# Order of the first products of a chunk, and of the summing matmuls, in the first graph loop of a GNN + mixture-of-experts kernel

## What was changed

For every chunk but the first, S(0) and S(1) are issued in steps 40 and 41 of the chunk ahead; the load of `ymov` for a chunk is issued in the middle of the chunk ahead instead of at the chunk's own head. From chunk 3 on the sums are issued at steps 10, 18, 26, 34 and 42, for two groups of four blocks each, with all `add_abs` first and the `add_cols` behind them (the last `add_abs` of the chunk last), instead of at steps 6, 10, ..., 42 for one group.

```diff
+def sums_at(k, s):
+
+    if k < 3:
+        return [s // GROUPS - 1] if s >= 6 and s % GROUPS == 2 else []
+    return [s // GROUPS - 2, s // GROUPS - 1] if s >= 2 * GROUPS and s % (2 * GROUPS) == 2 else []
...
         for k in range(CH):
-            if k:
-                load_ymov(k, k % 2)
             for l in range(0 if k else 4, LOADS):
+                if l == 5 and k + 1 < CH:
+                    load_ymov(k + 1, (k + 1) % 2)
                 load_next(2 if k and l in PAIRS[k] else 1)
...
+        def product_s(k, s):
+
+            if s == 0:
+                wait(pe, ymov_landed, 64 * (k + 1))
+            if k == 0 and s % Y_BLOCKS == 0:
+                pe.wait_ge(y_split, s // Y_BLOCKS + 1)
+            wait(pe, m_made, k * NB + s - 1)
+            pe.matmul(sbank[s % 2][:, 0:width(k)], ysta[:, s * P:(s + 1) * P], ymov[:, k % 2, 0:width(k)],
+                      start=True, stop=True).then_inc(s_made, 1)
+
         def a_iteration(k, agg, mid, run_ffn):
             S, n = SA, width(k)
             for s in range(STEPS):
-                if agg and s < NB:
-                    if s == 0:
-                        wait(pe, ymov_landed, 64 * (k + 1))
-                    if k == 0 and s % Y_BLOCKS == 0:
-                        pe.wait_ge(y_split, s // Y_BLOCKS + 1)
-                    wait(pe, m_made, k * NB + s - 1)
-                    pe.matmul(sbank[s % 2][:, 0:n], ysta[:, s * P:(s + 1) * P], ymov[:, k % 2, 0:n],
-                              start=True, stop=True).then_inc(s_made, 1)
+                if agg and (s < 2 and k == 0 or 2 <= s < NB):
+                    product_s(k, s)
+                if agg and NB <= s < NB + 2 and k + 1 < CH:
+                    product_s(k + 1, s - NB)
...
-                if agg and s >= 6 and s % GROUPS == 2:
-                    l = s // GROUPS - 1
-                    if l < LOADS - 1:
-                        add_abs(k, l)
-                    if l in PAIRS[k] and l != k:
-                        add_cols(k, l)
-                    if l == LOADS - 1:
-                        add_abs(k, l)
+                if agg:
+                    sums = sums_at(k, s)
+                    for l in sums:
+                        if l < LOADS - 1:
+                            add_abs(k, l)
+                    for l in sums:
+                        if l in PAIRS[k] and l != k:
+                            add_cols(k, l)
+                    if LOADS - 1 in sums:
+                        add_abs(k, LOADS - 1)
```

## The computation

```python
# x = x + _L0_gnn_ref(_layernorm(x), adj, h0, y)
adj_y = A * (y @ y.T)                      # 5000 x 5000, y one-hot of 16 classes
row_l1 = max(sum(abs(adj_y), axis=1), EPS)
adj_y = adj_y / row_l1
support = adj_y @ input
return (1.0 - AL) * support + AL * h0
# beside it, for the second graph layer: sum_j adj[i, j] * adj[j, i] for each row i
```

## Baseline

| | |
|---|---|
| time before, median of 3 runs | 1467.83 us (1463.45 to 1467.91) |
| the profiled execution's own time | 1466.82 us |
| its span | 1465.1 us |
| TensorE matmul busy | 1336.2 us (91%) |
| VectorE busy | 928.2 us (63%) |
| ScalarE busy | 654.5 us (45%) |
| GpSimd busy | 450.7 us (31%) |
| S products, L724 | 400, mean 636 ns |
| xn x m products, L740 | 800, mean 587 ns |
| `add_abs` products, L788 | 800, mean 601 ns |
| stretch of 377 to 437 us, one chunk | TensorE 59.48, VectorE 44.06, ScalarE 25.00 us busy; transfers 319 GB/s |

### Its profile

How to read it: one execution, slowest core, us unless ns; L and a number is a source line. 1 busy time by engine, 2 the same in 40 slices (tenths; PEclk the granted TensorE clock), 3 DMA queues, 4 the chain that set the end, 5 groups by cost and what they waited for, 6 DMA issues and landing times.

```text
span 1465.1 us, 20665 instructions
## 1 busy us (share of the span) xinstructions
PE 1336.2 (91%) x6536; PEld 815.5 (56%) x6536; DVE 928.2 (63%) x2670; ACT 654.5 (45%) x1108; POOL 450.7 (31%) x450
## 2 busy tenths in 40 slices
PE   4999899999999999999989999999999999999840
PEld 2444344454545444444878888566666666766520
DVE  6866767777686867777532222867776787762223
ACT  3445334444444434344444444565555555544310
POOL 2102020202020202022375554302322332367772
PEclk9999999999999999999999999999999999999985
DMA  9698888879797969798568552788887888746535
GB/s 313 231 366 304 311 304 315 296 297 333 257 342 264 341 227 353 244 323 275 176 205 296 183 191 78 288 294 319 310 317 278 317 316 290 231 133 182 143 93 215
DMA packets 117373, 386.38 MB, mean 264 GB/s; under 512 B 20113, under 2 KB 49587, under 8 KB 87824
## 3 DMA queue, kind: packets, MB, share of 16 engines
q1 hardware_dynamic: 77296, 327.32, 63.6%
q10 hardware_dynamic: 27136, 33.93, 6.7%
q0 software_dynamic: 12832, 23.81, 4.6%
HBM read 332.80 MB, written 57.41 MB: 266 GB/s over the span
## 4 chain that ended last, share of the span: by engine, by line
PE 55%; DVE 11%; issue 10%; POOL 7%; ACT 2%; DMA 2%; POOLq 0%; DVEq 0%; SPq 0%; ACTq 0%
PE agg L740 16%; PE d L844 6%; PE s L724 5%; POOL y_scratch L1805 5%; PE d L788 4%; DVE adj_over_wb L383 3%; PE d L678 2%; PE d L798 2%; POOL rows_scratch L1796 2%; PE u L911 2%; PE u L829 2%; PE agg L911 1%; PE agg L916 1%; PE misc L653 1%; PE u L831 1%
## 5 line engine op out<-in xcount | busy, mean ns | idle before, releaser
L740 PE MATMUL agg<-m,xn 128*128 128x512 f32 (+1 forms) x800 | 400.9, 587 | 0.0
L1063 ACT ACTIVATE mabs<-m 128x512 f32<-128x512 f32 (+1 forms) x400 | 243.8, 619 | 303.8 <-DVE m L1559 300.6
L1559 DVE TENSOR_TENSOR m<-s,ring 128x512 f32<-128x512 f32 (+1 forms) x400 | 268.2, 675 | 165.3 <-PE s L724 123.0
L724 PE MATMUL s<-ymov,ysta 128*128 128x512 f32 (+1 forms) x400 | 252.8, 636 | 30.5 <-DVE m L1559 16.7
L1796 POOL DMA_INDIRECT rows_scratch<-xrow,idx x160 | 170.9, 1068 | 296.0 <-DVE xrow L1304 105.2
L740 PEld LDWEIGHTS agg<-m,xn 128*128 128x128 f32 x800 | 152.7, 191 | 68.9 <-issue 46.7
L1805 POOL DMA_INDIRECT y_scratch<-yo,ids x164 | 161.0, 982 | 92.2 <-issue 57.3
L724 PEld LDWEIGHTS s<-ymov,ysta 128*128 128x128 f32 x400 | 75.8, 191 | 175.7 <-issue 94.4
L383 DVE TENSOR_TENSOR adj_over_wb<-ring,adj_over_wb 128x512 fp32r<-128x512 f32 (+1 forms) x216 | 138.9, 673 | 34.7 <-ACT adj_over_wb L1163 32.0
L1782 POOL TENSOR_TENSOR rstd<-vareps,mhalf 128x4 f32<-128x4 f32 x30 | 37.9, 1262 | 387.4 <-DVE vareps L1216 387.4
L1163 ACT CAST adj_over_wb<-ring 128x512 fp32r<-128x512 f32 (+1 forms) x216 | 125.8, 607 | 52.4 <-PE agg L918 26.1
(11 more groups left out here) (257 smaller groups left out, 2098.1 us busy)
## 6 DMA issues: line engine op xcount, KB each, us to landing
ring<-in_adj_in SPq DMA_DIRECT2D x180, 1024.0 KB, 5.8
ring<-in_adj_out SPq DMA_DIRECT2D x30, 1024.0 KB, 9.2
wb<-blob_scratch SPq DMA_DIRECT2D x27, 834.0 KB, 4.5
rows_scratch<-yo ACTq DMA_DIRECT2D x81, 260.0 KB, 4.8
stage<-in_adj_out SPq DMA_DIRECT2D x19, 1024.0 KB, 9.3
ring<-in_adj_in SPq DMA_DIRECT2D x20, 784.0 KB, 5.2
xt<-rows_scratch SPq DMA_DIRECT2D x54, 260.0 KB, 3.8
wbz<-blob_scratch SPq DMA_DIRECT2D x27, 193.0 KB, 3.1
```

What stands on the lines that cost most here:

```text
L724: pe.matmul(sbank[s % 2][:, 0:n], ysta[:, s * P:(s + 1) * P], ymov[:, k % 2, 0:n], start=True, stop=True).then_inc(s_made, 1)
L740: pe.matmul(abank[:, 0:n], xn[:, b, :], m[:, b % M_BUFS, 0:n], start=b == 0, stop=b == NB - 1).then_inc(S["agg_blocks"], 1)
L1063: act.activation(mabs[:, b % ABS_BUFS, 0:width(k)], m[:, b % M_BUFS, 0:width(k)], ACT.Abs).then_inc(abs_made, 1)
L1559: dve.tensor_tensor(m[:, s % M_BUFS, 0:width(k)], sbank[s % 2][:, 0:width(k)], slot_part(LOAD_AT[k, l, False][0], s % LB, width(k)), ALU.m ...
```

## Forecast, written ahead of the run

The prediction took TensorE's own stream to bound loop 1, until VectorE or the transfers catch up. From 1467.8 us it took 6.5 (heads) and 11 (bursts) and added 4 (new waits): about 1454 us, 8 in 10 between 1446 and 1464.

## Measured

Faster: a run takes 1.2% less time than it did.

The changed kernel takes 1451.46 us (median of 10 runs, 1448.13 to 1454.28) against 1468.77 us for the kernel before beside it (10 runs, 1463.45 to 1472.3): a ratio of 0.988, 95% interval 0.9863 to 0.9896, some 17.5 us less. The profiled execution has a span of 1447.3 us against 1465.1.

The account below looks back on a forecast made before the run.

Parts of the forecast that it names:

- the chunk heads: At each chunk's head, S(2) waits for m(0), begun only after S(0): 0.75 us at nine boundaries, about 6.5 us saved.
- fewer bursts of sums: Seven chunks have five bursts less each; entering and leaving the narrow 32-column products costs about 0.3 us: 11 us saved.
- taken back by VectorE: In eight-step stretches VectorE falls back about 1 us, with the router's work on top: some 4 us for new waits.
- The bound: In loop 1 TensorE is the bound, waiting almost only for VectorE's m: 12.8 us in 12 waits.
- The danger named: VectorE falls behind in eight-step stretches, 0.7 us in each of 35, transfers late: 1474 us; chance of slower 0.06.
- the one long wait of 4.6 us in the loop: TensorE's early wait for m in loop 1, 4.6 us, left out of the saving counted from the other 11 waits.

## Looking back

### Why the prediction was right, and what it missed

The forecast was 1454 us, between 1446 and 1464, from three terms: 6.5 us for the chunk heads, 11 us for fewer bursts of sums, 4 us taken back by VectorE. (A burst is a run of summing matmuls with 32 output rows between the plain ones of 128.) Measured was 1451.46 us. Direction, size and range held.

The main cause is that TensorE, which sets the length of the first loop, lost less time in it: the loop ends 20.1 us sooner. By one trace of each kernel, 7.7 us of this are the heads: 0.8 to 0.9 us at each from chunk 3's on, 0.4 at chunk 2's, and 1.2 up to chunk 1, where the start of the kernel scatters too. 5.2 are a load that the forecast did not price (chunk 2 became 6.08 us shorter, its share of the heads, 0.88, taken off). The remaining 7.2 are the sums, net. Some 2.3 us were lost again behind the loop. That the total came within 3 us of the forecast is in part luck: an unpriced gain and an unforeseen loss met.

**The bound, right.** The forecast had TensorE's own stream set the length of the loop. In chunks 3 to 8 it does. With the head alone changed (the first two S products and the load of `ymov` early, sums as before), chunks 3, 4, 6 and 7 shrank from 70 or 71 us by 0.87 to 0.91; with the sums alone, chunks 6 to 8 shrank by 1.7; with both, by 2.5 to 2.6. The parts add up within 0.1 us a chunk. In chunks 2 and 9 other things count, as told below.

**The chunk heads, right, a little too small.** The forecast took 0.75 us at each of nine heads, because S(2) waited for an m that was begun only after S(0). With only the two products moved, each of chunks 3, 4, 6, 7 was 0.86 to 0.89 us shorter and the kernel took 1460.44 us against 1466.26 (ratio 0.9955). The recorded waits at the heads are smaller, 0.60 or 0.61 us at seven of nine; the rest is the gap around the wait. The forecast's 0.75 is also the mean of 8.2 us in 11 waits, and three of those, 3.5 us together, are no heads (2.25, 0.93 and 0.34 us). So the size had some luck in it.

**The bursts, right.** The claim was that going into the 32-row products and out of them costs 0.3 us whatever the number of groups. With 34 bursts more and the same matmuls the kernel took 1475.43 us against 1465.32, and chunks 3 to 8 grew by 0.31 to 0.33 us for each added burst; with five bursts less each, chunks 6 to 8 fell by 0.34 us a burst. No matmul was removed, and the step from the last plain product to the first narrow one is 0.52 us whether the operands are fresh or a step old. So this is the price of changing from products of 128 output rows to those of 32 and back; which part of that change costs it (the array's division, the weight loads) was not separated. The Trainium skill, "TensorEngine Tiling (Array Packing)", Key Properties, says that a change of the tiling mode drains TensorE. The trace agrees as far as it can: 0.3 us go at each change in and out, with no wait recorded beside it; that it is a drain no row here shows.

**What VectorE takes back, right in kind and about right in size.** The danger named was that eight steps without a burst let VectorE fall behind. In chunks 3 to 8 it happened only where VectorE's products of both orientations (the edge products, L1586) and the router's small operations meet. Timeline of VectorE and TensorE after, chunk 3, steps 21 to 23:

```profile
255.58 0.18 DVE L1289 TENSOR_REDUCE red<-rank 128x4 f32<-128x32 f32 x1
255.80 0.19 DVE L1290 TENSOR_TENSOR second<-rank,red 128x32 f32<-128x32 f32 x1
256.02 0.19 DVE L1291 TENSOR_TENSOR oh<-first,second 128x32 bf16<-128x32 f32 x1
...
256.53 0.69 DVE L1576 TENSOR_TENSOR m<-s,ring 128x512 f32<-128x512 f32 x1 [0.31 <-PE agg L755]
257.14 0.68 DVE L1586 CUSTOM_DVE_ANT_0 ring<-ring 128x512 f32<-128x512 f32 x1
257.27 0.50 PE L731 MATMUL s<-ymov,ysta 128*128 128x512 f32 x1 [0.59 <-DVE m L1576]
```

S at 257.27 waits for the m that VectorE could only begin at 256.53. Before, the burst at step 22 of the same chunk covered this. It costs chunks 3, 4 and 5 some 0.8 us each. With the sums alone changed, chunks 3 and 4 became 0.76 and 0.77 us shorter where chunks 6 to 8 became 1.7 shorter. Chunk 5 became 1.44 shorter, because it got 0.6 us back: a later wait of 0.34 us for m, which it had before, is gone with the gap around it. In chunks 6 to 8 the blocks of these steps have no edge product and nothing is taken back. In chunk 9, 392 columns wide, TensorE's plain step is only 0.84 us (distance between two `xn x m` products), while VectorE with an edge product needs 0.96 to 1.04 (from one m to the next). The merged sums gave nothing there: from its first product to the copy of `agg` it took 52.9 us before and 53.6 after, though one group of sums fewer lies in between. The forecast's 11 minus 4, 7 us net, meets the 7.2 of the trace.

**What was missed: the load.** The forecast did not price the earlier load of `ymov`, and it set the one long wait of 4.6 us in the loop aside as not of the change. Most of that wait was the load's doing. Waits of VectorE in chunk 2, 137 to 225 us, before:

```profile
DVE wlow L383 <- DMA blob_scratch<-wlow: 6.7, 1, 6.7
```

and after:

```profile
DVE wlow L392 <- DMA blob_scratch<-wlow: 3.9, 1, 3.9
```

In chunk 2 VectorE overwrites a buffer of split weights once its store has landed; m waits behind that, and TensorE behind m. Before, the `ymov` load of chunk 2 was issued at 122.30 us, and the stores of the weights right behind it, into transfers that were then saturated. Timeline before:

```profile
122.30 2.41 SPq L533 DMA_DIRECT2D ymov<-ysta  x4
123.94 0.40 ACTq L979 DMA_DIRECT2D blob_scratch<-whigh  x1
124.38 0.89 ACTq L985 DMA_DIRECT2D blob_scratch<-wlow  x1
...
153.05 0.69 DVE L383 TENSOR_TENSOR wlow<-stage,whigh 128x512 fp32r<-128x512 f32 x1 [6.75 <-DMA blob_scratch<-wlow]
```

Eight kernels were traced. Four issue this load late: the one before, one with only the products early, one with only the sums merged, and one with more bursts. Four issue it early: the one after, one without the merged sums, one with nothing else changed, and one with this single load moved. From the issue of the `wlow` store to the operation that waits for it, 28.7 us pass here, and 28.1 to 28.3 in the three other kernels with the late load; in the four with the early load, 25.1 to 25.6. The same order holds one step on: TensorE's wait in that place is 4.1 to 4.9 us with the late load and 1.2 to 2.4 with the early one. And only with the long wait does TensorE lose its clock there. Windows of the kernel before:

```profile
154.39:157.80 3.41, 3.40 (x11) 1.15 (x15) 3.34 (x11) 1.25 (x2) 0.00 (x0) 0.50 0.21 78
178.30:181.70 3.40, 3.40 (x10) 2.18 (x9) 3.00 (x8) 2.71 (x5) 0.00 (x0) 0.50 1.02 421
```

Columns: window, its length, then the busy time of TensorE, its weight loads, VectorE, ScalarE and GpSimd; granted clock, share of the transfer engines, GB/s. A granted clock of 0.50 is 1.2 GHz. TensorE is busy throughout both stretches, so each takes up to 1.7 us that full clock would have given back; the first begins as the wait of 4.61 us ends. All four kernels with the late load show such a stretch, begun within this wait or at most 0.6 us behind it, and none of the four with the early load has one there. With that one load alone moved, the kernel took 1460.62 us against 1466.26 (ratio 0.996), and chunk 2 fell from 81.77 to 76.74 us: that is the cause, shown. The 5.0 us are the wait, shorter by 3.4 (4.61 to 1.25), and one half-clock stretch of up to 1.7.

The second stretch, at 178.30 us, is not clearly the load's. Of the other three kernels with the late load none has one there, and the kernel with the single load moved has one at 172.10. So the 5.2 us hold for this pair of traces. By the medians of whole runs the load is worth 5.9 us where it alone was moved for chunk 2, and 4.0 where all nine were moved. Why 0.25 MB hold the store up by 3 us was not isolated: transfers ran at 367 GB/s between 123.9 and 153.0 us, and at that rate 0.25 MB take 0.7 us, an estimate.

**Between the loop and the end.** Of the 20.1 us, 2.3 are not in the span. The matmuls behind the loop are the same in both kernels, so their starts can be compared one by one. One group of sums of chunk 9 now lies behind the copy of `agg`, but that costs nothing: the lead is still 20.1 us at the first product after the wait of 2.80 us in the expert stage, which both kernels have. Window just behind that wait, before:

```profile
735.80:739.20 3.40, 3.31 (x18) 2.59 (x19) 1.23 (x3) 2.08 (x4) 2.73 (x3) 1.00 0.55 65
```

and after, from 1.1 us behind the wait's end:

```profile
716.80:720.20 3.40, 3.40 (x13) 2.69 (x12) 0.17 (x1) 2.35 (x4) 2.79 (x3) 0.50 0.82 213
```

The second lost its clock and the first did not, and the lead falls to 18.8 us; all six other kernels, too, show a half-clock stretch that begins between 726 and 746 us. But this is made up at a later wait: the kernel before waits 1.20 us at 751.52, the one after has no wait at that product, and the lead is 20.2 us again. It is lost for good in the second graph layer, at another wait that both have. Before, in windows of that stretch:

```profile
1120.36:1123.77 3.41, 2.78 (x9) 2.40 (x10) 1.78 (x5) 1.62 (x4) 0.00 (x0) 0.50 0.18 74
1123.77:1127.20 3.43, 3.43 (x19) 2.65 (x18) 3.12 (x11) 2.41 (x6) 0.00 (x0) 1.00 0.11 21
```

and after:

```profile
1102.47:1105.88 3.41, 3.41 (x13) 2.95 (x12) 1.69 (x5) 1.92 (x4) 0.00 (x0) 0.50 0.00 0
1105.88:1109.30 3.42, 3.42 (x8) 2.08 (x7) 3.21 (x11) 1.87 (x4) 0.00 (x0) 0.50 0.30 72
```

TensorE waited 3.35 us there before and 3.63 after; half clock began within or behind the wait and lasted 3.4 us before and 6.8 after, and the lead falls from 20.2 to 17.9 us. The six other kernels show 10.2 us of half clock at this place (three of them) or none (three), so the loss belongs to this pair of traces and not, as far as is shown, to the change.

### What to carry to other kernels

Count what it costs to go into a differently shaped kind of matmul and out again from the distance of neighbours of one kind, and gather such matmuls; then ask which engine was catching up under them. The gain shrinks where that engine carries extra work (here in chunks 3 to 5), and it is gone where the engine's own step is the longer one (here in chunk 9). And when a change moves even a small transfer, look at which store or load it stood beside: 0.25 MB put in among the weight stores cost 4 to 6 us, more than half of the 7.2 that the sums brought.

### What was not expected of the hardware

- A single load of 0.25 MB ahead of a 1 MB store, in a stretch with the transfers saturated (share 1.01), goes with 3 us more from the store's issue to the operation that waits for it (28.1 to 28.7 us in the four kernels with the late load, 25.1 to 25.6 in the four with the early one). The Trainium skill, "DMA: Bandwidth & Descriptors", Queues, rings and completion order, says that each transfer engine takes turns between its queues packet by packet; by that rule more work on one queue does delay a store on another. The runs agree in direction; no row here shows the turns themselves.
- Waits of TensorE of 4.1 to 4.9 us went with the half clock in four of four kernels. A wait of 2.80 us at the same place of the program was followed by it in the kernel after and not in the one before, and a wait of 1.85 us was followed by it in one kernel where one of 2.43 was not in another. So the length of the wait alone does not decide it. The Trainium skill, "TensorE: Matmul & The Clock Gate", Part 1, has the clock follow how busy TensorE has lately been, in steps that do not start with the kernel. Equal waits with different outcomes agree with that; the steps themselves no row here shows.
- Chunk lengths in the part of the loop that TensorE bounds (chunks 3 to 8) repeat to 0.01 to 0.04 us between kernels where their code is the same, while whole runs scatter by 5 to 15 us: a part worth 0.3 us could be read from one trace each.
